# TensorE reads the next turn's expert column ahead of the down product, in a loop body of 16 turns

**Profile.** How to read it: one execution, slowest core, us unless ns; L and a number is a source line. 1 busy time by engine, 2 the same in 40 slices (tenths; PEclk the granted TensorE clock), 3 DMA queues, 4 the chain that set the end, 5 groups by cost and what they waited for, 6 DMA issues and landing times.

```text
span 1773.1 us, 38933 instructions
## 1 busy us (share of the span) xinstructions
PE 1603.7 (90%) x10530; PEld 1255.1 (71%) x10531; DVE 1430.1 (81%) x2915; ACT 1168.8 (66%) x1947; POOL 964.7 (54%) x844
## 2 busy tenths in 40 slices
PE   3789999999999999999998638999999999999997
PEld 3457767767676767777776527888888888888886
DVE  3678999999999999999999775676667666766665
ACT  2467887888887878787877744555555555555554
POOL 3475878787878777777776441332333233323323
PEclk8799999999999999999999868999999999999999
DMA  5455453535353535444445142333333333333332
GB/s 166 118 147 131 130 148 107 147 105 146 106 144 108 143 109 139 113 138 114 134 112 193 38 176 54 55 52 52 55 53 54 52 55 52 54 52 55 52 52 33
DMA packets 144483, 174.80 MB, mean 99 GB/s; under 512 B 18096, under 2 KB 128944, under 8 KB 139440
## 3 DMA queue, kind: packets, MB, share of 16 engines
q1 hardware_dynamic: 118128, 137.94, 28.2%
q0 software_dynamic: 25728, 35.67, 11.5%
q10 hardware_dynamic: 576, 0.56, 0.1%
HBM read 102.98 MB, written 70.59 MB: 98 GB/s over the span
## 4 chain that ended last, share of the span: by engine, by line
PE 55%; DVE 21%; issue 9%; ACT 4%; DMA 1%; DVEq 1%; POOL 0%; POOLq 0%; ACTq 0%; SPq 0%
PE ps_st L1683 12%; PE ps_st L1708 11%; PE ps_job L1718 7%; DVE mx L1058 6%; PE ps_job L1450 5%; PE ps_job L1722 4%; PE ps_job L1478 3%; PE ps_sm L1699 3%; PE ps_job L1537 3%; DVE mid_mem L1028 3%; PE ps_sm L1515 2%; DVE mid_mem L1183 2%; PE ps_st L1496 2%; PE ps_sm L1692 2%; DVE stage_mem L1028 2%
## 5 line engine op out<-in xcount | busy, mean ns | idle before, releaser
L745 POOL DMA_INDIRECT out_rows<-ysb,xb x136 | 212.0, 1559 | 499.8 <-DVE ysb L1395 465.1
L1058 DVE TENSOR_REDUCE mx<-ps_sm 128x2 f32<-128x512 f32 x512 | 335.8, 683 | 30.2 <-PE ps_sm L1515 29.6
L997 ACT CAST wd_parts<-wd_all 128x1024 fp32r x136 | 142.8, 1050 | 290.2 <-PE ps_job L1722 290.0
L1028 DVE TENSOR_TENSOR wd_parts<-wd_all,wd_parts 128x1024 fp32r<-128x1024 f32 x136 | 166.7, 1226 | 204.8 <-ACT wd_parts L997 204.5
L785 ACT ACTIVATE att_mem<-ps_st 128x1024 f32<-128x1024 f32 x256 | 264.4, 1035 | 3.3 <-PE ps_st L1496 2.3
L1683 PE MATMUL ps_st<-wg_high,xb_T 128*128 x544 | 206.1, 419 | 9.7 <-issue 7.6
L1708 PE MATMUL ps_st<-wu_high,xb_T 128*128 x544 | 204.6, 417 | 0.0
L1515 PE MATMUL ps_sm<-scores_mem 96*128 96x256 bf16 x1024 | 185.5, 277 | 13.5 <-DVE mx L1058 7.1
L1450 PE MATMUL ps_job<-mid_mem 128*128 128x256 f32 x736 | 177.1, 383 | 0.0
L628 POOL TENSOR_TENSOR mid_mem<-stage_mem 128x512 f32<-128x512 f32 x64 | 86.6, 1353 | 164.0 <-ACT stage_mem L772 163.7
L704 POOL DMA_INDIRECT sorted_rows<-hrow,slots x128 | 129.1, 1009 | 82.6 <-DVE slots L1248 42.8
(11 more groups left out here) (206 smaller groups left out, 3833.3 us busy)
## 6 DMA issues: line engine op xcount, KB each, us to landing
scores_mem<-k_parts SPq DMA_DIRECT2D x384, 64.0 KB, 2.4
xb<-sorted_rows SPq DMA_DIRECT2D x136, 136.0 KB, 2.1
k_parts<-stage_mem SPq DMA_DIRECT2D x32, 384.0 KB
q_parts<-stage_mem SPq DMA_DIRECT2D x32, 384.0 KB
scores_mem<-q_parts SPq DMA_DIRECT2D x32, 384.0 KB, 5.0
stage_mem<-in_xT SPq DMA_DIRECT2D x32, 256.0 KB, 2.8
scores_mem<-q_parts SPq DMA_DIRECT2D x32, 256.0 KB, 5.5
mid_mem<-in_xT SPq DMA_DIRECT2D x32, 256.0 KB, 2.7
```

Of the source, the lines that this page charges most:

```text
L745: pool.indirect_dma_start(out=out, out_offset=bass.IndirectOffsetOnAxis(ap=xb[:, n.par, ROW_ID:ROW_ID + 1].bitcast(U32), axis=0), in_=ysb[ ...
L997: act.copy(wd_parts[:, :, 0], wd_all[:, bass.ds(column, 2 * FF)].rearrange("p (k d) -> p k d", k=4)).then_inc(f_wh.sem, 1)
L1028: return v.tensor_tensor(o, a, b, op)
L1058: v.tensor_reduce(mx[:, :, h], ps_sm[h % 2][:], AX.X, ALU.max).then_inc(v_max.sem, 1)
```

**Timings so far.**

- median of 3 runs: 1776.75 us (1775.16 to 1779.47)
- profiled execution: 1774.88 us, span 1773.1 us
- TensorE matmul (PE): 1603.7 us busy, 90%
- TensorE weight load (PEld): 1255.1 us busy, 71%
- VectorE (DVE): 1430.1 us busy, 81%
- ScalarE (ACT): 1168.8 us busy, 66%
- GpSimd (POOL): 964.7 us busy, 54%

**Task.**

```python
logits = x @ gate_w
probs = jax.nn.softmax(logits, axis=-1)
topk_w, topk_idx = jax.lax.top_k(probs, K)          # K = 2
topk_w = topk_w / jnp.sum(topk_w, axis=-1, keepdims=True)
...
for e in range(E):                                  # E = 8
    g = jax.nn.silu(x @ gate_proj_w[e])             # 256 x 512
    u = x @ up_proj_w[e]                            # 256 x 512
    y = g * u @ down_proj_w[e]                      # 512 x 256
    out = out + y * combine[:, e:e + 1]
```

**Change tried.** In TensorE's program, each turn but the last of a loop body reads the expert column of the next block after its up product and ahead of its down product, and the next turn's gate product uses that register. The first turn of a loop body reads its column where it stood. The 128 turns of the loop are 8 passes with 16 turns in place of 16 passes with 8; `Batch` gets `per_loop`, so that buffers still go round by 8. The other engines' loops stay as they were.

```diff
--- before.py
+++ after.py
@@ -87,14 +87,16 @@
 
 
 
-    def __init__(self, i, offset, count=NB, cycle=UNROLL):
+    def __init__(self, i, offset, count=NB, cycle=UNROLL, per_loop=None):
+        per_loop = cycle if per_loop is None else per_loop
         self.par, self.index, self.turn = offset % cycle, offset, offset // cycle
         if i is not None:
-            self.index, self.turn = i * cycle + offset, i + offset // cycle
-        self.i, self.offset, self.count, self.cycle = i, offset, count, cycle
+            self.index = i * per_loop + offset
+            self.turn = (i if per_loop == cycle else i * (per_loop // cycle)) + offset // cycle
+        self.i, self.offset, self.count, self.cycle, self.per_loop = i, offset, count, cycle, per_loop
 
     def back(self, n):
-        return Batch(self.i, self.offset - n, self.count, self.cycle)
+        return Batch(self.i, self.offset - n, self.count, self.cycle, self.per_loop)
 
     @property
     def there(self):
@@ -1667,9 +1669,14 @@
             ).then_inc(table_made, 1)
             pe_.wait_ge(tables_ready, 3)
 
-            def ffn(n_x, n_g, n_d):
+            next_column = []
+
+            def column_of(n):
+                return pe_.value_load(exp_tab[0:1, bass.ds(n.index, 1)], min_val=0, max_val=(NE - 1) * 2 * FF)
+
+            def ffn(n_x, n_g, n_d, ends_loop):
                 if n_g.there:
-                    at = pe_.value_load(exp_tab[0:1, bass.ds(n_g.index, 1)], min_val=0, max_val=(NE - 1) * 2 * FF)
+                    at = next_column.pop() if next_column else column_of(n_g)
                     if n_g.i is None and n_g.offset == 0:
 
                         pe_.wait_ge(high_made, PARTS)
@@ -1709,6 +1716,8 @@
                                               w[:, bass.ds(at + k * FF, FF)],
                                               start=(k == 0 and n == 0), stop=(k == 1 and n == 2))
                     last.then_inc(f_u.sem, 1)
+                    if not ends_loop and n_g.back(-1).there:
+                        next_column.append(column_of(n_g.back(-1)))
                 if n_d.there:
                     pe_.wait_ge(f_guT.sem, f_guT.of(n_d))
                     pe_.wait_ge(f_wl.sem, f_wl.of(n_d))
@@ -1723,7 +1732,14 @@
                                           start=False, stop=(k == 3))
                     last.then_inc(f_y.sem, 1)
 
-            ffn_steps(pe_, ffn, 0, 1, 2)
+            per_loop = 2 * XBUF
+            for k in range(XBUF):
+                ffn(*(Batch(None, k - n, NBLK, XBUF) for n in range(3)), k == XBUF - 1)
+            with pe_.Fori(0, (NBLK - XBUF) // per_loop) as i:
+                for k in range(per_loop):
+                    ffn(*(Batch(i, XBUF + k - n, NBLK, XBUF, per_loop) for n in range(3)), k == per_loop - 1)
+            for k in range(2):
+                ffn(*(Batch(None, NBLK + k - n, NBLK, XBUF) for n in range(3)), False)
 
 
 def by_partition(a):
```

**After the run.** Faster: a run takes 1.4% less time than it did.

| | before | after |
|---|---|---|
| median | 1778.11 us (1775.16 to 1779.83, 4 runs) | 1751.90 us (1749.04 to 1753.07, 4 runs) |
| profiled span | 1773.1 us | 1751.0 us |

The ratio is 0.9855, 95% interval 0.9841 to 0.9869: 1.45% faster, or 26 us.

What follows compares the result with a forecast made beforehand. The prediction took TensorE to bound the expert part; 5.8 us from 8 fewer loop crossings and 8.2 us from long turns made 14 us, of which a little would stay as a stall, giving 1764 us, range 1753 to 1773.

Steps and rivals of the forecast that it cites:

- That TensorE bounds the expert part, and that nothing else gets in the way: Expert part at the end: TensorE busy 493.24 of 500 us, nothing else near the bound, so all 14 us count.
- The rival by which a body of twice the length stalls every turn: Instruction supply stalls 0.1 us more per turn over 136 turns, giving about 1782 us; chance of slower 0.05.
- That a turn without a stall lasts 4.93 us: Expert loop: shortest of four turns (5.66, 4.93, 5.10, 4.95 us) taken as floor; every second turn about 0.17 us longer.
- The term for the reads: Ahead of the gate product: three long turns in each of 16 passes at 0.17 us, 8.2 us saved.
- The remark that the floor may fall "a little": Expert loop: a turn's floor may fall a little below 4.93 us, since every turn now holds a read; no size.
- That crossings of the loop's end cost 0.73 us each and 8 fewer save 5.8 us: Turn over the loop's end: 0.73 us longer than the shortest; crossings halved from 16 to 8, saving 5.8 us.
- That the read is hidden because the matmuls right ahead of it are wide: Read behind the up product: six matmuls twice as wide as the last four down matmuls queue more work; no separate size.
- The statement that no semaphore holds TensorE there: Ahead of the gate product: TensorE's only idle time is 6.1 us of "issue" in 12 places, with no semaphore holding it.

**Why the prediction was right on the side and wrong on the size and the reason.**

**The main cause of the outcome.** Reading the column early took away a stall from every turn of TensorE that doesn't cross the loop's end, not from every second one. In the kernel before, TensorE's sequencer stood at the wait for the low half of `gu_T` (the transposed input of the down product, kept as a high half and a low half), which VectorE finishes late (at 1408.59 us in one turn), and only then came to the column read; the read started 0.1 us later, and the first weight load of the gate product followed 1.08 to 1.12 us behind the low half in every plain turn looked at. That was 0.1 to 0.3 us too late to follow the down product without a gap. With the read moved ahead of that wait the plain turn went from about 5.0 us on average to 4.82 us. The early reads alone, with the loop body left at 8 turns, made the kernel 21 us faster (ratio 0.9881, 0.9853 to 0.9910); the body of 16 turns alone made it 4 us faster by the ratio (0.9976, 0.9962 to 0.9991) and 3 us by the medians.

**That TensorE bounds the expert part, and that nothing else gets in the way: right.** VectorE was busy for 343.62 of 500 us before and for 354.27 after, since the same work comes round faster. Nothing new appeared in the waits of TensorE. The rival by which a body of twice the length stalls every turn did not come: the plain turns in the body of 16 last 4.81 to 4.84 us. Its price was added up wrong: 0.1 us in 136 turns are 13.6 us, which against a gain of 14 us give some 1776 us, not 1782.

**That a turn without a stall lasts 4.93 us: wrong, and this is the step that put the time out of the range.** The prediction took the shortest of four turns as the floor and counted only the excess of the others, 0.17 us in three turns of each pass, 8.2 us in all. The shortest turn held a stall too. Its gate product took 1.50 us where the up product, with matmuls of the same number and shape, took 1.39 us. Against the measured floor of 4.82 us, a pass of 8 turns of 40.6 us before held 40.6 - 8 x 4.82 = 2.0 us of stall, 33 us in 16 passes; two kernels that take the whole stall away measured just this: without the wait for the low half 1743.91 against 1776.54 us, and with one column read for all turns 1745.51 against 1778.19 us. The term for the reads was 8.2 us and measured 21 us. The gaps were counted in the matmuls' waits alone, 12 in 500 us; the waits of the weight loads in the same stretch have 42 (14.8 us). The remark that the floor may fall "a little" saw the risk and gave it no number; 0.11 us a turn is some 13 us over the 120 turns with an early read.

**That crossings of the loop's end cost 0.73 us each and 8 fewer save 5.8 us: right in size.** The longer body alone measured 4.3 us by the ratio, with an interval of about 1.6 to 6.8 us, and 2.6 us by the medians. With the reads left late it replaces a crossing by an average plain turn and not by the shortest: in the chain before these last 5.58 and 5.00 us, so 8 crossings are 4.6 us. With early reads a crossing costs 5.67 - 4.82 = 0.85 us, and the change keeps 8 of them, 6.8 us: take these from 1751.9 us and 1745.1 us are left, what the kernels without any stall take.

**That the read is hidden because the matmuls right ahead of it are wide: wrong.** With the read put behind four short transposes, ahead of the up product, the kernel took 1753.56 us, as good as the change (ratios to before 0.9864, 0.9844 to 0.9885, and 0.9855, 0.9841 to 0.9869). With the read left behind the four short down matmuls, but without the wait for the low half, it took 1743.91 us, and the stall was gone. That queued work covers the read holds, but the width of the last group doesn't measure that work: at the read the array had 1.0 us left before the next gate product in the kernel before (1408.7 to 1409.7 us), and 1.6 to 1.9 us before the product behind the read in either of these two kernels (1408.7 to 1410.33 us and 1406.7 to 1408.45 us by the timeline, up to 0.24 us more by the chain). What sets it is where the last late wait stands. The statement that no semaphore holds TensorE there followed from a view that doesn't show it: the semaphore let the four down matmuls through in time, and held only what came behind them in program order.

The read alone isn't the cause either, nor the wait alone: take away either one, and the stall goes, that of the crossings included. The stall comes of the two run one behind the other, in the 1.1 us that follow the low half. Of these the read up to its bounds assertion takes some 0.6 us (1408.7 to 1409.3 us); what fills the 0.4 us from there to the first weight load (1409.68 us) stays open.

The Trainium skill, in "Perfetto Trace Analysis", section "Sequencer Loop", says that a sequencer pushes engine instructions into a queue and executes control instructions itself. By that rule a read can be done while matmuls ahead of it still wait their turn, and the trace agrees: after the change the read at 1406.6 us stands behind an up product in the program whose first matmul starts at 1407.80 us.

The Trainium skill, in "DMA: Bandwidth & Descriptors", section "Latency and other measured facts", gives a floor of some 600 ns for `tensor_load`. The trace of the kernel before has a median of 302 ns for the instruction itself, half of that figure, and the measurement decides here; from its start to the bounds assertion behind it are 0.5 to 0.6 us.

**What to carry to other kernels.**

Where TensorE is the bound and a turn has a wait that comes late, a register read should stand ahead of that wait, not behind it; which matmuls are its neighbours mattered less here (1753.56 us against 1751.90 us). To find such a stall, compare a matmul group's time in the chain with that of a group of the same shape elsewhere in the turn, and the distance from each semaphore's releaser to the next group's first weight load: a distance that stays constant over turns of different length, as the 1.08 to 1.12 us did here, points to the wait, and a run without it tells. Ask for the waits of the weight loads too, not of the matmuls alone. The shortest turn in a trace is not a floor as long as every turn carries the suspected cost.

**What the runs showed of the hardware.**

TensorE's sequencer ran far ahead of the array: after the change it did the read at 1406.6 us, while the array was at the last three gate matmuls (starts 1406.53 to 1406.99 us) and had six transposes and six up matmuls still before it, and started the next down matmul at 1409.26 us. A semaphore wait ends this lead, since the read behind it started 0.1 us after the releasing instruction ended, though the array was never idle for the wait.

A crossing of the loop's end costs nothing of its own here. With one read for all turns and the loop of 8 turns kept, TensorE was busy for 500.00 of 500 us, crossings included. With a read behind the late wait and the crossing, as in the kernel before, the crossing put the gate product's load 1.57 to 1.62 us behind the low half in place of 1.08 to 1.12 us, about 0.5 us more; in the change the read after a crossing starts at 1420.0 us, 0.5 us behind the end of the low half (1419.48 us), instead of 0.1 us as in the plain turns of before. Without the late wait the read and the crossing together were hidden as well. That this 0.5 us is the branch and the fetch behind it is only argued; no run took them apart.
